# The slots' position shift moved into the third convolution's loop

### What does this kernel compute?

```python
def spline_conv(x, row, col, basis, idx, W, b):       # W: [125, Fin, Fout]
    z = jnp.einsum('ni,kio->nko', x, W).reshape(N * K, Fout)
    msg = jnp.einsum('es,eso->eo', basis, z[col[:, None] * K + idx])
    out = segment_sum(msg, row, N)
    return out / jnp.maximum(deg, 1.0)[:, None] + b

basis, idx = spline_basis(pseudo)                      # 3-d, degree 1, 5 knots a side
h = elu(spline_conv(ones((N, 1)), row, col, basis, idx, stn1_w, stn1_b))   # first
h = elu(spline_conv(h, row, col, basis, idx, stn2_w, stn2_b))              # second
h = elu(h @ stn3_w + stn3_b)
t = h @ stn4_w + stn4_b                                # 3 values a node
new_pseudo = clip(pseudo + t[col] - t[row], 0.0, 1.0)  # the shift
basis2, idx2 = spline_basis(new_pseudo)
x = x + spline_conv(x_norm, row, col, basis2, idx2, conv_w, conv_b)        # third
```

### What was edited?

`conv_by_source`, which served the second and third convolution, is split into `second_conv` (unchanged work) and `third_conv`; `shift_positions` is gone. In `third_conv` the gather for chunk k+3 and the narrowing and adding run inside chunk k. The narrowing multiplies in four parts, one for each round, from two PSUM banks instead of eight. The shifts of the groups' own nodes (`g.own`) come by one indirect DMA a chunk inside the loop. SyncE, not ScalarE, issues the loads of `dst_rows`. The first 384 edge writes run in the first convolution's block.

```diff
 def first_conv(g, c, stn1_w, stn1_b):
...
+    sending = Sending(g, loop_bufs, "c1")
...
                 sp.wait_ge(s_w, 32)
+                bring_edges(g, sp, sending, EARLY // DEEP)
+
+            @block.gpsimd
+            def _(pool):
+                send_edges(g, pool, sending, EARLY)
...
-def shift_positions(g, c):
+def third_conv(g, c, w_dram):
...
+    pt = c.enter_context(nc.psum_tensor("c3_pt", [P, 2, 512], F32))
+    small = c.enter_context(nc.psum_tensor("c3_small", [P, 512], F32))
+    pf, pn, ps = small[:, 0:F], small[:, F:3 * F], small[:, 3 * F:3 * F + CH * 3]
...
+            def choose(k, half, rnd):        # VectorE
+                dve.wait_ge(s_dst, k + 1)
+                dve.wait_ge(s_got, k * ROUNDS + (rnd + 1 + 2 * ROUNDS))
+                tiles = slice(rnd * TR, (rnd + 1) * TR)
+                dve.tensor_tensor(chosen[:, tiles, :, :].rearrange("p j h d -> p (j h) d"),
+                                  pt[:, rnd % 2, 0:TR * HB * 3].rearrange("p (n d) -> p n d", d=3),
+                                  hot_hi[:, half, tiles, :].rearrange("p j h -> p (j h)").unsqueeze(2)
+                                  .to_broadcast([P, TR * HB, 3]), ALU.mult).then_inc(s_chosen, 1)
...
+            def chunk(i, half, first, left):        # VectorE
+                k = i * 2 + half
+                if left >= 2:
+                    make_hats(k + 2, 0)
+                if left >= 3:
+                    choose(k + 3, 1 - half, 0)
+                if left >= 2:
+                    make_basis(k + 2, half, i + 2, 0)
+                if left >= 3:
+                    choose(k + 3, 1 - half, 1)
+                if not first:
+                    add(k - 1)
+                dve.tensor_scalar(hot[:, :], g.iotaf[:, 0:2 * P], g.node_in[:, ds(k, 1)], None,
                                   ALU.is_equal).then_inc(s_hot, 1)
+                if left >= 2:
+                    make_hats(k + 2, 1)
+                if left >= 3:
+                    own_shifts(k + 3, 1 - half, i + 2 + half)
+                    choose(k + 3, 1 - half, 2)
+                if left >= 4:
+                    dst_hots(k + 4, half, i + 3)
+                if left >= 3:
+                    take_own(k + 3)
+                if left >= 2:
+                    make_basis(k + 2, half, i + 2, 1)
+                if left >= 3:
+                    choose(k + 3, 1 - half, 3)
+                    move(k + 3)
...
+            def gather(k, half, rnd):        # TensorE
+                if rnd == 0:
+                    pe.wait_ge(s_dst, k + 1)
+                pe.wait_ge(s_chosen, k * ROUNDS + (rnd + 1))
+                pe.sem_inc(s_pe_turn, 1)
+                for j in range(TR):
+                    t = rnd * TR + j
+                    for n in range(6):
+                        last = pe.matmul(pt[:, rnd % 2, j * 3 * HB:(j + 1) * 3 * HB],
+                                         hot_lo[:, half, n // 3, t * P:(t + 1) * P], g.tparts[:, n % 3, n // 3, :],
+                                         start=(n == 0), stop=(n == 5))
+                last.then_inc(s_got, 1)
...
+            def chunk(i, half, first, left):        # TensorE
+                k = i * 2 + half
+                for rnd in range(ROUNDS):
+                    if left >= 1:
+                        outer_products(k + 1, 1 - half, rnd)
+                    if rnd == 0 and not first:
+                        fold_out(k - 1, k + 4 if left >= 2 else NCK + 1)
+                    if rnd == 1 and not first:
+                        node_sums(k - 1)
+                    weigh(k, half, rnd)
+                    if left >= 3:
+                        gather(k + 3, 1 - half, rnd)
+                        if rnd == 2:
+                            spread(k + 3)
```

More of the change, by code:

```diff
@@ L881, in __init__, with bring_edges @@
         self.s_tick = g.sem(f"s_{tag}_pool_turns_send")
-def bring_edges(g, sp, v, first, turns, before=None):
+def bring_edges(g, sp, v, turns):
     rows = g.edge_rows.rearrange("(p t) w -> p t w", p=P)
@@ L889, in bring_edges @@
     with sp.Fori(0, turns) as i:
-        if before is not None:
-            before(i)
         for r in range(DEEP):
-            k = i * DEEP + (first + r)
+            k = i * DEEP + r
             sp.wait_ge(v.s_sent[r], i * (STEP * 16) + 16)
@@ L1221, in _ @@
             sp.dma_start(weights[:, :, :], w_dram).then_inc(s_w, 16)
[L1222 to L1235, removed]
-                for half in range(2):
-                    sp.wait_ge(s_away[half], LOOP * 16 + 16)
+            with sp.Fori(0, LOOP) as i:
+                for half in range(2):
+                    k = i * 2 + half
+                    sp.wait_ge(s_kept_h, k + 1)
+                    sp.dma_start(near_rows[:, ds(k * CH, CH), :], near_h[:, half, :, :]).then_inc(s_away[half], 16)
+            for half in range(2):
+                sp.wait_ge(s_away[half], LOOP * 16 + 16)
         @block.gpsimd
@@ L1250, in fetch @@
                                             ).then_inc(s_near[half][q // TR], 16)
[L1252 to L1257, removed]
+            with pool.Fori(0, LOOP) as i:
+                for half in range(2):
+                    fetch(i, half)
         @block.vector
@@ L1285, in _ @@
             dve.sem_inc(s_basis, 4)
[L1286 to L1300, removed]
+            for h in range(2):
+                dve.sem_inc(s_away[h], 16)
+                take_index(h, h)
+            PART = 7
+            BASE, S = st.n, 2 * PART
             def make_basis(k, half, loads, part):
                 st = Steps(dve, s_dve, k * S + BASE + (S - PART if part else 0))
[L1305 to L1309, removed]
                 at = g.edges[:, ds(k * CH + part * HALF, HALF), :]
                 tiles = slice(part * HALF, (part + 1) * HALF)
[L1312 to L1316, removed]
+                st.do(dve.tensor_copy(v.pos[:, :, :], at[:, :, 0:3]))
                 hat_z = spline_hats(dve, st, v, HALF)
@@ L1323, in make_basis @@
                                   hat_z.unsqueeze(2).to_broadcast([P, HALF, KS * KS, KS]), ALU.mult)
[L1324 to L1333, removed]
+                for r in (2 * part, 2 * part + 1):
+                    dve.wait_ge(s_near[half][r], loads * (TR * 16))
+                dve.wait_ge(s_away[half], loads * 16)
+                kept = dve.tensor_copy(near_h[:, half, tiles, :], near[:, half, tiles, H:H + F])
+                if part:
+                    kept.then_inc(s_kept_h, 1)
+                    take_index(k + 2, half)
                 dve.tensor_tensor(apart[:, part, :, :, :],
@@ L1459, in chunk @@
                     weigh(k, half, rnd)
-                    if rnd == 0 and not last and shifted:
-                        spread(k + 2)
-            if shifted:
-                spread(0)
             for rnd in range(ROUNDS):
                 outer_products(0, 0, rnd, 1)
-            if shifted:
-                spread(1)
             all_chunks(pe, chunk)
@@ L1588, in _ @@
                             t[:, :, 0:3].rearrange("p (h b) d -> p b h d", b=2), rest[:, :, :, :])
-def shift_positions(g, c):
+def third_conv(g, c, w_dram):
     nc, sem = g.nc, g.sem
-    sb = lambda n, s, d=F32: g.sb(n, s, d, c)
+    sb = lambda n, s, d=F32: g.sb(f"c3_{n}", s, d, c)
+    sm = lambda n: sem(f"s_c3_{n}")
+    KP = P // F
+    HALF = CH // 2
+    ROUNDS, TR = 4, CH // 4
+    LOOP = NCK // 2
+    REP = P // (2 * F)
+    total = g.acc
+    weights = sb("weights", [K3, F, F])
+    v = hat_buffers(sb, HALF, 1)
+    basis = sb("basis", [P, 2, HALF, K3])
+    apart = sb("near_apart", [P, 2, HALF, 2, F])
+    side, real = sb("side", [P, 2]), sb("real", [P, HALF, 2])
+    near, bits = sb("near", [P, 2, CH, F]), sb("lane_bits", [P, 3], I32)
+    sending = Sending(g, c, "c3")
+    outer = sb("products", [K3, 2, F, P])
+    fold = sb("fold", [P, F])
+    turned, y = sb("group_out_turned", [P, P]), sb("group_out", [P, F])
+    hot = sb("node_hot", [P, 2 * P])
+    own_idx = sb("own_idx", [P, DEEP], U32)
+    own, own_wide, own_pos = sb("own_shift", [P, 2, 4]), sb("own_wide", [P, CH, 3]), sb("own_pos", [P, CH, 3])
+    in_tile, of_group = sb("in_tile", [P, CH]), sb("of_group", [P, P])
     rows = sb("dst_rows_in", [P, 2, CH * P], F16)
@@ L1609, in _ @@
         def _(sp):
-            bring_edges(g, sp, sending, 0, EARLY // DEEP)
-        @block.scalar
-        def _(act):
-            with act.Fori(0, LOOP) as i:
-                for half in range(2):
-                    k = i * 2 + half
-                    act.wait_ge(s_row_free, k + 1)
-                    act.dma_start(rows[:, half, :], g.dst_rows[ds(k * CH, CH), :].rearrange("t e -> (t e)").unsqueeze(0)
-                                  .to_broadcast([P, CH * P])).then_inc(s_row[half], 16)
+            sp.wait_ge(s_set, 1)
@@ new lines, in _, with dst_rows, four_chunks @@
+            sp.dma_start(weights[:, :, :], w_dram).then_inc(s_w, 16)
+            def dst_rows(k, half):
```

(235 more changed lines are left out.)

126 lines of the change are left out of this document (47 added, 79 removed).

### What does the profiler show before the change?

The page is one execution under the profiler, slowest core; times in us unless marked ns, Lnnn a source line. Parts: engine busy times, 40 slices in busy tenths (PEclk is TensorE's granted clock), DMA queues, the critical chain, the costliest instruction groups (busy, mean ns, idle before and its releaser), DMA issues. The chain is left out here.

```text
span 13232.7 us, 401603 instructions
## 1 busy us (share of the span) xinstructions
PE 8963.5 (68%) x143297; PEld 7954.5 (60%) x143298; DVE 8546.7 (65%) x20078; ACT 5455.4 (41%) x10970; POOL 7273.0 (55%) x7160
## 2 busy tenths in 40 slices
PE   7666666644457777767666566666666588888887
PEld 7655556643346666666655466555555477777774
DVE  5677777768854444444333588655555599999994
ACT  0000000000026666666655000355555466666663
POOL 0477777750027777777765474466666433333331
PEclk6555555555558888888888788899999767766665
DMA  1122222210012222222499232111111111111110
GB/s 52 37 69 67 68 67 67 68 53 0 0 30 48 48 48 48 48 48 49 44 39 38 51 87 86 36 21 21 22 21 21 37 49 48 49 49 48 49 49 19
DMA packets 514592, 594.48 MB, mean 45 GB/s; under 512 B 280353, under 2 KB 280757, under 8 KB 513887
## 3 DMA queue, kind: packets, MB, share of 16 engines
q1 hardware_dynamic: 309916, 392.50, 10.2%
q0 software_dynamic: 183296, 123.50, 9.6%
q10 hardware_dynamic: 21312, 77.60, 1.8%
HBM read 529.72 MB, written 63.39 MB: 45 GB/s over the span
## 5 line engine op out<-in xcount | busy, mean ns | idle before, releaser
L1367 ACT ACTIVATE c_products<-c_pa 125x512 f32<-125x512 f32 (+1 forms) x4736 | 3348.4, 860 | 3051.8 <-PE c_pa L1419 3029.2
L1247 POOL DMA_INDIRECT c_near<-h_rows,c_idx x2368 | 2528.3, 1068 | 1841.1 <-DVE c_idx L1280 1007.7
L1419 PE MATMUL c_pa<-c_near_apart,c_basis 32*125 32x128 f32 x37888 | 1555.3, 306 | 1775.4 <-ACT c_products L1367 1125.4
L1419 PEld LDWEIGHTS c_pa<-c_near_apart,c_basis 32*125 32x125 f32 x37888 | 1337.5, 205 | 2045.1 <-issue 2045.0
L739 POOL DMA_INDIRECT slots<-slot_stage,slot_idx x1568 | 1822.1, 1162 | 497.7 <-issue 477.6
L1431 PE MATMUL c_py<-c_products,c_weights 125*64 125x128 f32 (+1 forms) x28416 | 1850.8, 310 | 0.0
L908 POOL DMA_INDIRECT edges_b<-c_send_rows,c_send_idx x1184 | 1349.5, 1140 | 701.8 <-DMA c_send_idx<-edge_idx 352.2
L1431 PEld LDWEIGHTS c_py<-c_products,c_weights 125*64 125x64 f32 (+1 forms) x28416 | 1518.8, 147 | 125.7 <-issue 32.6
L1979 PE MATMUL acc_mi_mo<-msg,hot_e 128*128 128x32 bf16 x33984 | 1438.3, 187 | 66.8 <-issue 58.3
L1979 PEld LDWEIGHTS acc_mi_mo<-msg,hot_e 128*128 128x128 bf16 x33984 | 1317.0, 104 | 176.2 <-issue 107.2
L276 PE MATMUL acc_s<-hot_col,hot_row 128*123 128x78 f16 x3136 | 757.0, 410 | 949.1 <-ACT start_table L696 843.3
(11 more groups left out here) (337 smaller groups left out, 16134.1 us busy)
## 6 DMA issues: line engine op xcount, KB each, us to landing
rows<-local_rows SPq DMA_DIRECT2D x472, 256.0 KB, 3.4
hi_rows_in<-hi_rows SPq DMA_DIRECT2D x392, 256.0 KB
dst_rows_in<-dst_rows ACTq DMA_DIRECT2D x148, 512.0 KB
rows_both<-hi_rows SPq DMA_DIRECT2D x196, 196.0 KB
c_near<-h_rows,c_idx POOLq DMA_INDIRECT x2368
near_h<-c_near_h SPq DMA_DIRECT2D x148, 256.0 KB
c_near<-near_h SPq DMA_DIRECT2D x148, 256.0 KB, 2.7
slots<-slot_stage,slot_idx POOLq DMA_INDIRECT x1568
```

The lines of the kernel that those rows point to most:

```text
L1247: pool.indirect_dma_start(near[:, half, q, :], None, g.h1_rows, bass.IndirectOffsetOnAxis(idx[:, half, q:q + 1], 0), bounds_check=NBLK * P ...
L1367: last = act.activation(by_round[:, half, r, rnd * TR:(rnd + 1) * TR], pa[0:K3, r, 0:TR * P].rearrange("p (j e s f) -> p e j s f", e=REP, ...
L1419: last = pe.matmul(pa[0:K3, r, j * P:(j + 1) * P], basis[at, q // HALF, q % HALF, :], apart[at, q // HALF, q % HALF, :, :].unsqueeze(1) .t ...
```

### How long did it take before?

| | us |
|---|---|
| median of 3 runs (lowest, highest) | 13256.5 (13251.01, 13258.16) |
| the profiled execution's own time | 13234.93 |
| its span in the trace | 13232.7 |
| TensorE matmul busy | 8963.5 (68%) |
| VectorE busy | 8546.7 (65%) |
| GpSimd busy | 7273.0 (55%) |
| ScalarE busy | 5455.4 (41%) |

### Did it help?

Run time went down by 5.3%.

| | before | after |
|---|---|---|
| median of 8 runs, us | 13257.58 (13251.01 to 13268.28) | 12558.32 (12554.55 to 12564.92) |
| span of the traced execution, us | 13232.7 | 12561.8 |
| VectorE busy, us | 8546.7 (65%) | 8551.3 (68%) |
| TensorE busy, us | 8963.5 (68%) | 8912.3 (71%) |

The ratio is 0.9473, 95% interval 0.9463 to 0.9483: 699 us less. Every engine is busy for as long as before to within 1%; only the span shrank.

A forecast was written before the change was run, and what follows sets the result against it. VectorE was taken to bound the merged loop. From 13256.5 us, less 918 (shift pass) and 2018 (third convolution), plus 2398 (merged loop) and 25, less 15, came about 12730 us, range 12580 to 12900.

The forecast's parts named there:

- VectorE becomes the limit: Merged third-convolution loop: VectorE takes over the shift pass's work and sets the pace, with TensorE below it at 13.2 us a chunk.
- The gather is hidden behind ScalarE's copies: Merged loop: 96 gather matmuls, about 4.2 us of TensorE a chunk, run behind the weighing while ScalarE copies.
- The early writes count zero: First convolution: the 384 edge writes moved there stay hidden, as GpSimd is idle and VectorE sets the pace; zero us.
- The wait for the spread shifts vanishes: Merged loop: VectorE's wait for the group shifts, 195.3 us in 88 chunks before, should go, being asked a chunk earlier.
- 16.2 us a chunk: Merged loop: VectorE's time per chunk, from 9.9 us, about 6.1 us and 0.2 us; 148 chunks give 2398 us.
- its own work and short waits: Third convolution: VectorE's 13.64 us a chunk less 3.7 us waiting for TensorE, leaving 9.9 us.
- about 6.1 us of the pass: Merged loop: the shift pass's work that VectorE takes over, about 6.1 us a chunk.
- The 0.2 us for the four parts: Merged loop: estimated extra VectorE time a chunk for four products in place of one, 0.2 us.
- The chunks gathered ahead of the loop: Before the merged loop: three chunks gathered in advance, estimated to add 25 us.
- the block boundary: Between the two former stages: one block boundary fewer, put at about 15 us saved.

### Why was the prediction right in its mechanism and too high in its time?

**The main cause.** The shift pass took 6.20 us a chunk as a stage of its own, VectorE being nearly full there. Inside the third convolution's loop it costs 1.8 us a chunk: the changed kernel took 12558.32 us, and 12293.58 us with the far nodes' shift left out. The difference, about 4.4 us x 148 chunks = 650 us, is nearly the whole gain, and the trace shows it where it should be: from the end of the shift network to the end of the third convolution 3018.5 us became 2355.3, 663 us less. It was VectorE's idle time in the third convolution (5.6 of 13.64 us a chunk) that took the pass in. With the shift left out the loop still takes 13.64 us a chunk, in the new order too, so the new order alone does not change that pace. By the waits it is the alternation of outer products on TensorE with copies on ScalarE: in the third convolution before (8700 to 9900 us) TensorE waited 410.1 us for the copies, and ScalarE waited for the outer products as follows:

```profile
ACT c_products L1367 <- PE c_pa L1419: 491.7, 342, 2.3
```

No run shortened either of the two, so this part is read from the waits and not shown by an experiment.

**VectorE becomes the limit: right.** The prediction said that VectorE would set the merged loop's pace. With VectorE's sum cut to half (0.84 us a chunk less work) the kernel took 12424.35 us, 134 us less. With half of TensorE's gather matmuls left out (TensorE busy about 1 us a chunk less) it took 12568.88 us, no less than with all of them.

**The gather is hidden behind ScalarE's copies: right.** TensorE's waits for those copies fell from 410.1 us in 88 chunks to 55.0 us in 78. In the merged loop with half of the gather left out they were 138.6 us in 78 chunks, and with none of the shift left 336.7 us in 88.

**The early writes count zero: right.** The 384 writes that moved beside the first convolution were put at nothing. Moved alone, with the rest as before, they gave a ratio of 1.0007 (0.9997 to 1.0017): 9 us longer in the first convolution, 8 us shorter in the shift pass.

**The wait for the spread shifts vanishes: right, but worth nothing by itself.** VectorE's wait for the shifts of the groups' own nodes went from 195.3 us to 0.0. With the shift left out the new order brought it down to 45.2 us as well, and the loop was no faster, because the wait for a free basis buffer took its place (288.9 us, 132.5 before). The prediction subtracted both waits, 3.7 us a chunk, from the loop's 13.64 us; that was right only because the pass's work came in to fill them.

**The step that failed: 16.2 us a chunk.** The prediction added 9.9 us of "its own work and short waits" from the third convolution to about 6.1 us of the pass, which held short waits of its own, and an estimated 0.2 us for making the narrowing's product in four parts. Measured: 15.37 us, so 0.83 x 148 = 123 us of the 172 us between 12730 and 12558 lie here. The mechanism was right and this term was too large. By the traces, VectorE's busy time a chunk is nearly the sum of the two stages (8.05 + 5.36 = 13.41 us, now 13.48), but its idle time is not: (1200 - 708.1 - 327.8) / 88 = 1.86 us beyond the waits for TensorE in the third convolution and (800 - 691.9) / 129 = 0.84 us in the pass make 2.70 us, and the merged loop has (1200 - 1052.6) / 78.1 = 1.89 us, 0.24 us of it a wait for the gather (18.4 us in 78 chunks). Short waits of one stage are covered by instructions of the other. Two of them show it. These are VectorE's waits for its own instructions before, in the third convolution (8700 to 9900 us) and in the pass (7500 to 8300 us):

```profile
DVE acc_conv L920 <- DVE c_near_apart L1334: 57.5, 88, 0.7
...
DVE dst_hot L1641 <- DVE slot_edges L1656: 64.0, 122, 0.7
```

and after, in the merged loop (8000 to 9200 us), where the second has no idle time any more:

```profile
DVE acc_conv L915 <- issue: 15.3, 78, 0.2
...
L1672 DVE TENSOR_SCALAR c_dst_hot<-c_dst_rows_in,nodecol 128x2048 bf16<-128x2048 f16 x156 | 109.8, 745 | 0.0
```

That is 57.5 / 88 = 0.65 us a chunk down to 0.20, and 64.0 / 129 = 0.50 us down to none. With the shift left out, in the new order, the first is back (8000 to 9200 us), so it is the pass's instructions that cover it:

```profile
DVE acc_conv L915 <- DVE c_near_apart L1726: 57.7, 88, 0.7
```

The 0.2 us for the four parts was too small by itself. In the pass the one product took 1.45 us a chunk:

```profile
L1649 DVE TENSOR_TENSOR t_chosen<-pt_t,dst_hot_hi 128x1248 f32<-128x1248 f32 x129 | 186.9, 1449 | 1.8 <-PE pt_t L1687 1.8
```

The four take 4 x 0.483 = 1.93 us, 0.48 us more. VectorE's busy time grew by 0.07 us only, because it counts the time in which two instructions overlap once, and more of them overlap: the single durations sum to 1.06 us a chunk more than the busy time in the merged loop, and to 0.50 + 0.24 = 0.74 us in the two stages.

The timeline of VectorE in the merged loop (start, duration) shows how close independent instructions lie:

```profile
8201.08 0.28 DVE L852 TENSOR_TENSOR c_hats<-c_ramp 128x120 f32<-128x120 f32 x1
8201.39 0.37 DVE L854 TENSOR_TENSOR c_outer<-c_hats 128x200 f32<-128x200 f32 x1
8201.68 0.17 DVE L1714 TENSOR_TENSOR c_real<-slot_edges,c_side 128x16 f32<-128x16 f32 x1
```

L854 needs the result of L852 and starts 0.03 us after its end; L1714 needs nothing of L854 and starts 0.08 us before its end. The Trainium skill, in "VectorE: DVE Perf Modes" under "The DRAIN you can't avoid", says that the next operation does not start until the pipe is empty, and adds that one that is not held starts earlier; this trace agrees with the addition.

**The other 49 us.** The chunks gathered ahead of the loop, less the block boundary, were put at +10 us; the merged stretch shows about -2 beside 148 chunks at its pace (3018.5 - 148 x 19.84 = 82 us before, 2355.3 - 148 x 15.37 = 80 us after). The sort ended 21 us earlier in the trace, which the change does not touch and the prediction had no term for, and the first convolution took 9 us more. The remaining 25 us or so are about the 28 us by which the traced executions differ less than the timed ones; they are not located.

### What carries over to other kernels?

A stage that fills one engine can be moved into a loop where that engine waits for others; what it then costs is the merged loop's new pace less the old one, not its own time (here 1.8 us a chunk and not 6.20). To estimate the new pace, sum the busy time of each engine over both stages, take the largest, and add the short waits of a single stage, since those of one stage are in part filled by the other. Here this gives 13.41 + 1.86 = 15.27 us for VectorE, and 15.37 us was measured; that is one case, and a starting point rather than a rule. Removing a wait from an engine that does not set the pace can move the wait elsewhere, as it did here; check this by leaving work out of the loop and looking whether the pace changes.

### What did the runs show of the hardware that was not expected?

The granted clock that the records show in the sort stage (500 to 2500 us) was 0.50 in four traces (before, half gather, half sum, shift left out) and 1.00 in two (the changed kernel, the early writes alone), that is, one or the other of the two levels, 1.2 and 2.4 GHz. The stage's time does not go with it: its slot writes ended at 2865 us (0.50, before), 2868 us (1.00, early writes alone), 2844 us (1.00, changed) and 2847 us (0.50, half gather), and the wide matmuls there, whose ends the profile models, show 446 ns at the one level and 445 ns at the other. Over whole executions of the changed kernel the mean granted clock was about 0.83 or 0.72, and the times do not go with it either: 12557.2 us at 0.836, 12557.3 us at 0.724. So a lower clock in the records of this stage could not be turned into time.

The sort ended about 20 us earlier in all four traces with the merged loop (2844 to 2849 us) than in the two without it (2865 and 2868 us), though its code is the same. GpSimd's slot writes there, 1000 to 2500 us, took 1150 to 1155 ns against 1165 to 1167; with 1,568 of them that comes to 16 to 27 us, about what the stage gained. That they set its time was not tested, nor why they are shorter.

GpSimd's indirect edge writes took 1015 ns in the mean beside the shift pass and 1209 ns beside the first convolution. The second mean mixes two kinds. In the trace of the changed kernel 287 of the 384 writes took about 0.97 us, and 97 took about 1.9 us; all 97 began while VectorE's product that makes the basis (2.24 us) was under way, and ended about 0.85 us after it. Three instructions from the timeline of the changed kernel:

```profile
3010.18 0.97 POOL L903 DMA_INDIRECT edges_b<-c_send_rows,c_send_idx  x1 [0.30 <-issue]
3010.27 2.24 DVE L994 TENSOR_TENSOR basis<-outer,hat_mask 128x2000 f32<-128x2000 f32 x1
...
3011.46 1.90 POOL L903 DMA_INDIRECT edges_b<-c_send_rows,c_send_idx  x1 [0.30 <-issue]
```

The product itself took 2.24 us throughout, also where a write was under way when it began, as here. VectorE's one-hot compare of 2,048 values took 773 ns in the pass with the writes beside it and 750 ns without them (7700 to 8300 us). The Trainium skill, in "SBUF — State Buffer" under "SBUF: two separate sides", describes the port pair that VectorE and GpSimd share as an exclusive lock, with the loser fully blocked. The trace agrees for a write that begins during the product, which is held up until about the product's end; for the product that begins during a write it shows no hold-up.
